# Attention products of two of four query tiles as plain fp32 products

### What does this kernel compute?

```python
theta = conv1x1(x, theta_w, theta_b).reshape(n, c // 8, N).transpose(0, 2, 1)
phi = maxpool2(conv1x1(x, phi_w, phi_b)).reshape(n, c // 8, M)
energy = jnp.einsum('nid,ndj->nij', theta, phi)
attention = jax.nn.softmax(energy, axis=-1)
g = maxpool2(conv1x1(x, g_w, g_b)).reshape(n, c // 2, M)
out = jnp.einsum('ncj,nij->nci', g, attention)
out = out.reshape(n, c // 2, h, w)
out = conv1x1(out, out_w, out_b)
return gamma * out + x
```

### What was edited?

For the steps of tiles 0 and 1 (s below 8) the value product takes the unsplit fp32 probabilities `expT` and an unsplit fp32 copy of the values, `gT_whole`, in one matmul. `probs_hi` and `probs_lo` are left out for these steps, and the waits follow. ScalarE writes `gT_whole` from PSUM ahead of each high part of `gT`.

```diff
+WHOLE = 2
+def in_parts(s):
+    return s >= WHOLE * TL
+def parts_through(s):
+    return max(s + 1 - WHOLE * TL, 0)
...
+        gT_whole = sb("gT_whole", [P, JC, DV])
...
-            for s in range(NS):
+            for s in range(WHOLE * TL, NS):
                 probs_hi(s)
...
             def turned_g_hi(p):
                 act.wait_ge(gt_mm, p + 1)
+                nc.scalar.copy(gT_whole[:, p], psum[:, g_bank(p), 0:P])
                 nc.scalar.copy(gT[:, 0, p], psum[:, g_bank(p), 0:P]).then_inc(gt_hi, 1)
...
             def exponent2(s):
                 if s >= PRING:
-                    act.wait_ge(pt_lo, s - PRING + 1)
+                    if in_parts(s - PRING):
+                        act.wait_ge(pt_lo, parts_through(s - PRING))
+                    else:
+                        act.wait_ge(pv_mm, s - PRING + 1)
...
             def attend(s):
                 t, q = divmod(s, TL)
-                pe.wait_ge(pt_lo, s + 1)
+                if in_parts(s):
+                    pe.wait_ge(pt_lo, parts_through(s))
+                else:
+                    pe.wait_ge(ex2, 2 * (s + 1))
...
                 for jj in range(2):
+                    if not in_parts(s):
+                        ins = nc.tensor.matmul(psum[:, B_O], gT_whole[:, 2 * q + jj], expT[:, s % PRING, jj],
+                                               start=q == 0 and jj == 0, stop=q == TL - 1 and jj == 1)
+                        continue
                     ins = split_product(psum[:, B_O], gT[:, 0, 2 * q + jj], gT[:, 1, 2 * q + jj],
...
             def probs_lo(s):
-                dve.wait_ge(pt_hi, s + 1)
+                dve.wait_ge(pt_hi, parts_through(s))
...
-                if 1 <= s <= NS:
+                if 1 <= s <= NS and in_parts(s - 1):
                     probs_lo(s - 1)
```

### What does the profiler show before the change?

The page is one execution under the profiler, slowest core; times in us unless marked ns, Lnnn a source line. Parts: engine busy times, 40 slices in busy tenths (PEclk is TensorE's granted clock), DMA queues, the critical chain, the costliest instruction groups (busy, mean ns, idle before and its releaser), DMA issues.

```text
span 197.0 us, 2894 instructions; the slowest of 8 cores (193.9 to 197.0 us)
## 1 busy us (share of the span) xinstructions
PE 176.5 (90%) x1072; PEld 150.2 (76%) x1072; DVE 134.9 (68%) x219; ACT 108.6 (55%) x195; POOL 28.2 (14%) x58
## 2 busy tenths in 40 slices
PE   0779999999999999999999999978989699699972
PEld 0779999999999899998868578645667477488851
DVE  1165496468757887795466979886879895856542
ACT  5245472557446924944445963778958659345210
POOL 1000000000000000000200460002414424326300
PEclk9969999999999999999999999996579999999999
DMA  5999999999999990000000170000000015015113
GB/s 131 276 305 328 322 349 314 322 287 311 319 299 324 316 290 35 3 0 0 0 3 20 33 213 0 0 5 2 2 0 0 0 53 163 0 53 160 53 53 106
DMA packets 10941, 26.86 MB, mean 136 GB/s; under 512 B 1200, under 2 KB 2352, under 8 KB 10928
## 3 DMA queue, kind: packets, MB, share of 16 engines
q1 hardware_dynamic: 10928, 26.68, 42.8%
HBM read 24.32 MB, written 2.10 MB: 134 GB/s over the span
## 4 chain that ended last, share of the span: by engine, by line
PE 65%; DVE 11%; ACT 9%; DMA 6%; SPq 4%; issue 3%; ACTq 0%; DVEq 0%
PE psum L583 9%; PE psum L585 9%; PE psum L584 9%; PE psum L603 7%; DMA in_ring<-in_xT 6%; PE psum L604 5%; PE psum L605 5%; ACT psum L512 4%; PE psum L810 3%; PE psum L606 3%; PE psum L842 3%; SPq L299 2%; PE psum L634 2%; PE psum L639 2%; DVE xT L1008 2%
## 5 line engine op out<-in xcount | busy, mean ns | idle before, releaser
L603 PE MATMUL psum<-xT 128*128 128x258 f32 x128 | 45.0, 352 | 8.1 <-DVE xT L1005 4.9
L1008 DVE TENSOR_TENSOR xT<-in_ring,xT 128x1024 fp32r<-128x1024 f32 x31 | 37.5, 1223 | 17.9 <-ACT xT L432 17.8
L432 ACT CAST xT<-in_ring 128x1024 fp32r<-128x1024 f32 x31 | 32.3, 1051 | 12.0 <-DMA in_ring<-in_xT 12.0
L604 PE MATMUL psum<-xT 128*128 128x258 f32 x128 | 37.4, 292 | 0.0
L605 PE MATMUL psum<-xT 128*128 128x258 f32 x128 | 37.3, 291 | 0.0
L603 PEld LDWEIGHTS psum<-xT 128*128 128x128 f32 x128 | 25.4, 198 | 8.8 <-issue 4.9
L606 PE MATMUL psum<-xT 128*128 128x130 f32 x128 | 29.5, 230 | 0.0
L372 POOL TENSOR_SCALAR pT<-expT 128x1024 fp32r<-128x1024 f32 x16 | 19.0, 1190 | 49.2 <-ACT expT L531 49.2
L604 PEld LDWEIGHTS psum<-xT 128*128 128x128 f32 x128 | 25.7, 200 | 0.1
L605 PEld LDWEIGHTS psum<-xT 128*128 128x128 f32 x128 | 25.4, 198 | 0.0
L606 PEld LDWEIGHTS psum<-xT 128*128 128x128 f32 x128 | 25.3, 198 | 0.0
(11 more groups left out here) (184 smaller groups left out, 315.1 us busy)
## 6 DMA issues: line engine op xcount, KB each, us to landing
in_ring<-in_xT SPq DMA_DIRECT2D x31, 512.0 KB, 11.5
xl<-in_x SPq DMA_DIRECT2D x8, 512.0 KB, 12.2
xadd<-in_x SPq DMA_DIRECT2D x4, 512.0 KB, 5.0
out_y<-ostage SPq DMA_DIRECT2D x8, 256.0 KB, 2.6
in_ring<-in_xT SPq DMA_DIRECT2D x2, 256.0 KB, 2.9
wgtT<-in_wgtT SPq DMA_DIRECT2D x1, 256.0 KB, 9.6
theta<-theta SPq DMA_DIRECT2D x4, 64.0 KB, 2.0
w1T<-in_w1T SPq DMA_DIRECT2D x1, 192.0 KB, 9.2
```

The costliest lines, as they stand in the source:

```text
L432: nc.scalar.copy(xT_hi(n), xt_in[:, n % XRING]).then_inc(tr_hi, 1)
L603: nc.tensor.matmul(gram_bank(b, GRAM_C)[:, 0:SYMW], own[:, 0:P], own[:, 0:SYMW], start=first, stop=last)
L604: nc.tensor.matmul(gram_bank(b, GRAM_A)[:, 0:SYMW], low[:, 0:P], own[:, 0:SYMW], start=first, stop=False)
L1008: tt(xT_lo(n), xt_in[:, n % XRING], xT_hi(n), ALU.subtract).then_inc(tr_lo, 1)
```

### How fast was the old version?

| what | value |
|---|---|
| time, median of 3 runs (lowest to highest) | 198.46 us (197.66 to 198.48) |
| the profiled execution's own time | 198.99 us |
| its span on the slowest core, core 4 | 197.0 us |
| spans of the eight cores | 193.9 to 197.0 us |
| mean granted TensorE clock, core 4 / cores 3 and 5 | 0.963 / 1.000 |
| busy share of TensorE, VectorE, ScalarE, GpSimd | 90%, 68%, 55%, 14% |
| `exponent2`, two ScalarE instructions a step | 596 ns each |
| `exponent1`, one ScalarE instruction a block, and its accumulator read | 1094 and 211 ns |
| `probs_hi` on GpSimd, 16 times | 1190 ns each |

### What did the forecast say?

TensorE was taken to set the pace in steps 2 to 8, ScalarE close to it. Product +0.9 and +1.7, splits about -0.6, copies +0.8 were summed to +2.8 us; forecast 201.1 us, range 199.0 to 203.2.

### What happened to the run time?

Slower: a run takes 1.6% more time than it did.

The kernel after takes 201.59 us (median of 4 runs, 201.24 to 202.03) against 198.30 us (4 runs, 197.66 to 198.48): ratio 1.0159, 95% interval 1.0134 to 1.0183. The profiled execution took 201.62 us; its slowest core, core 7, has a span of 199.5 us.

The account below looks back on a forecast made before the run.

Parts of the forecast that it names:

- the longer product: Attention steps of tiles 0 and 1, TensorE: plain fp32 products cost 0.34 us more a step, about 0.9 at half clock.
- two smaller terms: Around attention: missing splits give back about 0.6 us at step 6; copies of `gT_whole` on ScalarE cost +0.8.
- The price of the product: TensorE, full clock: a plain fp32 product of 512 columns takes 0.87 us, 0.17 more than the split product.
- The steps on the path: Attention: step 2 (half clock) +0.9 us, steps 3 to 5 and 7 to 8 +1.7 together; step 9 hides behind ScalarE.
- What the missing splits give back: Step 6: VectorE no longer puts 1.22 us of low parts ahead of the shift, giving back about 0.6 us.
- ends no wait elsewhere: Outside step 6: freed GpSimd and VectorE time ends no wait, so no gain was counted.
- The copies on ScalarE: Eight copies of `gT_whole`, some 0.26 us each, while ScalarE is nearly full; about three on the path, +0.8 us.
- The way to the other side: Attention: TensorE's extra time vanishes in ScalarE waits, shorter shift chain pays at both tile ends; about 197.3 us; faster: 0.08.

### Why was the prediction right?

The change makes the kernel 1.6% slower, 201.59 us against 198.30. The forecast was 201.1 us, and its main mechanism, the longer product, held; two smaller terms were too small, and their errors nearly cancel. **The main cause is that a plain fp32 matmul takes TensorE longer than the three fp32r matmuls that it replaces, 0.86 against 0.70 us at the full clock and 1.71 against 1.28 us at half, in a stage where TensorE sets the pace.** With three fp32r matmuls put back for these tiles (the high part of the probabilities used in place of the low one as well), and everything else of the change left in, the kernel is 0.2% above before instead of 1.6%: the product costs 2.8 us.

The net loss needs the clock as well. On some cores TensorE's granted clock falls to half for about 10 us at the start of attention; such a core is called a falling core here. The attention stage, from the first to the last matmul of the second pass's scores, grew from 50.2 to 51.6 us on a falling core and from 48.2 to 48.3 us on a core at the full clock. With 21 filler matmuls that kept every core's mean clock above 0.985, in both kernels, 0.7 us of the 3.3 were left (1.1 by the ratios).

Three kernels in a row split the loss, each by its ratio to the kernel before measured beside it: the eight extra copies on ScalarE alone cost 0.79% (1.6 us), leaving the splits out then takes 0.60% back (1.2 us), and the fp32 product adds 1.40% (2.8 us). The forecast had put these terms at +0.8, -0.6 and +2.6 us. The copies were thus 0.8 us too low and the splits 0.6 us too low, with opposite signs: that the total came so close is in part luck. (The forecast's terms, +2.8 us on the 198.46 us known then, give 201.3 and not the 201.1 us that it states.)

Point by point:

- *The price of the product.* It was read from small plain fp32 products of layer 0, which stand in the trace as two records of 0.217 us for 256 columns, and doubled to 0.87 us for 512. Measured: four records, two products, in 1.72 us, 0.86 each. Right. The Trainium skill, "FP8 and Floating Point Precision", section TensorE Precision Notes, says that true fp32 goes through the array in four passes; the trace agrees, with 0.86 us against 0.233 us for one fp32r matmul of the same size, a factor of 3.7.
- *The steps on the path.* Forecast were 0.9 us for the step at half clock and 0.34 for each of five more; the slowest core paid 0.85 and 0.31. Right in price and number: 0.85 and five times 0.31 are 2.4 us, by which the product lengthens the stage of a falling core (51.6 us, against 49.2 with the fp32r product put back). The steps are not quite those named. On the chain of waits the fourth product, at 153.65 us, is missing, because ScalarE and VectorE are later there; the eighth, at 167.33 us, which the forecast hid behind ScalarE, is on it.
- *What the missing splits give back.* Forecast was 0.6 us at the end of tile 0 and nothing elsewhere. With the fp32r product put back it is 1.0 us on a falling core (stage 49.2 against 50.2 us) and 1.8 us on a core at full clock (46.4 against 48.2). On the latter TensorE had also waited 0.83 us for the shift of tile 1, in step 2, behind VectorE's split, and with the splits gone it does not; this wait does not show on the slowest core, where TensorE at half clock was the later one. The step "ends no wait elsewhere" was thus wrong for cores at full clock, since the forecast read one core only. On the falling cores 0.6 was too low by 0.4 us, and which wait the rest comes from stays open.
- *The copies on ScalarE.* Forecast were three copies of 0.26 us on the path, 0.8 us. The way from the first pass's first matmul to the second pass's first grew by 0.6 to 0.7 us on every core: the size is right, its parts are not, since a copy delays what follows by 0.15 to 0.17 us only, and four of them count. Missed was what came beside it. With the copies alone the kernel took 200.50 us against 198.72, +1.8 us (1.6 by the ratio), though a falling core paid only 0.6 to 0.7: 16 of 24 cores had a mean clock of at most 0.975, the mark of a falling core, against 22 of 144 before. This term, about 1 us, was not in the sum.
- *The way to the other side.* The forecast named it: TensorE's extra time vanishes in waits for ScalarE while the shorter shift chain pays at both tile ends. On full-clock cores that is nearly what happens: the stage grows by 0.1 us. It does not decide the time, because the slowest core is mostly a falling one: in all four runs after, and in 14 of 18 runs before, counting ties. The three runs before without a falling core took 197.2 to 197.85 us, the others 198.46 to 199.2.

On the slowest cores of the two profiles the sum is: product +2.4, splits -1.0, way up to the second pass +0.7 us, 2.1 us; the spans differ by 2.5, of which 0.3 had arisen ahead of attention. The rest of the 3.3 us fits the larger number of falling cores (16 of 32 after, 22 of 144 before), among which the slowest counts. The copies alone bring that number up, but that it is what makes them dearer than their delay is argued and was not isolated.

### What carries over to other kernels?

Three fp32r matmuls of a split product were cheaper for TensorE here than one plain fp32 matmul, 0.70 against 0.86 us for 128 keys by 512 queries. Leaving the split out gave 1.2 us back and the dearer product took 2.8: by this reckoning it pays only where the engines that make the parts are the limit and TensorE has room. Read the price of a number format from any small product in the same trace before changing a large one, and count its records. Where cores differ in clock, take the terms of the sum from the slowest core, but read a fast one too: it shows which waits stand behind the first.

### What did the runs show of the hardware?

TensorE's clock falls to half (1.2 instead of 2.4 GHz) without a long pause. On core 4 of the kernel before the engine was busy for 3.50 of the 5 us from 130 to 135 us, with waits below 1 us each, and the granted clock then stood at 0.50 for about 10 us, through products that followed each other closely; core 5, about 1 us ahead in the program and busy for 3.22 us in the same stretch, kept 1.00. Two stretches of each (view by windows: us; length and busy us of TensorE with count, then its weight loads, VectorE, ScalarE and GpSimd; granted clock; DMA share, GB/s), core 4 first:

```profile
130.00:135.00 5.00, 3.50 (x16) 1.75 (x14) 4.32 (x12) 4.11 (x11) 0.00 (x0) 0.97 0.01 2
135.00:140.00 5.00, 4.74 (x11) 3.39 (x11) 3.41 (x4) 4.05 (x9) 1.65 (x2) 0.50 0.01 3
...
130.00:135.00 5.00, 3.22 (x14) 1.66 (x13) 3.85 (x11) 4.59 (x11) 0.00 (x0) 1.00 0.00 0
135.00:140.00 5.00, 4.14 (x16) 2.60 (x15) 4.83 (x5) 4.97 (x11) 2.67 (x3) 1.00 0.01 3
```

After the fall some cores had 1.00 again in about 3.5 us, others after about 10. With 21 filler matmuls in that place, some 2.5 us of work as estimated from their spacing of about 0.12 us, all eight cores of the profiled execution kept 1.00 from 125 to 160 us, and the kernel before became 0.5% faster (0.9949, interval 0.9933 to 0.9965). The Trainium skill, "TensorE: Matmul & The Clock Gate", Part 1, describes a gate with these two levels that is set by how busy the engine has been; the filler agrees with it, and the two cores with like busy times and unlike clocks show that the same program can go either way.
